# A merged eight-turn pipeline: the order on the tensor and vector engines, and the last output matmuls taken into the last turn

## The chip, the core and the metric

The kernel runs on one core of a Trainium2 chip. The metric is the device time of one execution in microseconds (us). Engines are named as in the profile: PE (matmul), PEld (its weight load), DVE (vector), ACT (scalar), POOL (GpSimd), SP (issues the DMAs).

## The reference, cut to what matters

`x` has 8 batches of 512 positions with 128 channels. Four layers follow each other, each as `x = x + layer(layernorm(x))`: windowed attention, a gated recurrence ("ffn"), a mixing layer ("attn_b"), and the ffn again with the same weights.

```python
# mixing layer: k, v, r are matmuls of x mixed with the position before it; then over positions
wkv_t = (e1 * aa + e2 * v_t) / (e1 * bb + e2 + 1e-09)
aa, bb, pp = e1b * aa + e2b * v_t, e1b * bb + e2b, p2
out = (sigmoid(r) * wkv) @ W_o.T
# ffn: the recurrence runs over the 8 batches, its state c is 512 x 128
c = f * c + i * g          # f, i sigmoid, g tanh of x_b @ w.T + c @ u.T + bias
h = tanh(x_b @ wo.T + c_final @ uo.T + bo)     # for every batch, after the last step
```

## The kernel before, in words

Channels lie on the 128 partitions, a batch is a tile of 512 columns. Attention takes the first 1200 us of the span and is not touched. The first ffn's recurrence follows it. What the change touches is the block after that, `mix_and_second_pass` (L1334): the first ffn's outputs, the norm of the mixing layer, the mixing layer, the norm of the second ffn and its recurrence run as one pipeline of 15 turns. `turns()` (L1383) gives in turn j the batch that each of eight stages works on, stage n on batch j - n (so stages begin in turn n and end in turn n + 7). Each engine has its own hand-written order of instructions within a turn, and semaphores join them. The stages:

- b0: `h`, two matmuls on PE (L1404, L1405), tanh on ACT (L1478), added to x on POOL (L1537).
- b1: norm of the mixing layer (`TurnNorm`, L1296): `centre` on PE (L298), square and copy on ACT (L303, L1311), `sums`, eight one-column matmul passes on PE (L308), which wait for that copy; `guard` on DVE (L314), `root` on POOL (L319), `diag` on ACT (L1320), `spread_out` on PE (L1325), `scale` on DVE (L1331).
- b2: keys and values on PE (L1396 and L1397, four passes each of k and v), copy of v on ACT (L1488); on DVE the running maximum (L1601) and the two arguments d2 and d1 (L1606, L1609); on ACT their relus and exponentials (L1498 to L1502).
- b3: r on PE, exponentials (L1468 to L1472) and the gate's tanh (L1508) on ACT, products on POOL (L1533, L1543, L1551, L1556), on DVE the scans of bb and aa (L1572, L1617), the denominator (L1582, L1596) and its reciprocal (L1624).
- b4: ratio and gate on DVE (L1587, L1590), the out matmul on PE (L1447). b5: out added to x on DVE (L1577).
- b6: norm of the second ffn, the same lines as b1. b7: a step of the second recurrence in two halves of 256 columns: input and state matmuls on PE (L1194, L1202), three tanh on ACT (L1249), three products on DVE (L1275 to L1281).

Orders that the change meets, within one turn before it:

```
PE : h, centre b1, centre b6, k, v, sums b1, step half 0, sums b6, r, step half 1, spread b1, spread b6, out
DVE: scan bb, add out, denominator, ratio, gate, guard b1, denominator + e2, maximum, d2, d1, guard b6,
     scan aa, products half 0, reciprocal, scale b1, products half 1, scale b6
ACT: exponentials b3, tanh h, squares and copies, copy v, diag b1, tanh half 0, relus and exponentials b2,
     gate tanh, diag b6, tanh half 1
```

After the 15 turns PE runs for all 8 batches one `wo` matmul of 512 columns (L1453), then one state matmul of 512 columns (L1456). ACT's tanh (L1517) and DVE's add (L1633) follow batch by batch, with two output buffers, so that the tanh of batch b waits for the add of batch b - 2. SP stores each batch as it is added (L1639).

Of the kernel before, what the change touches and what calls it, by code (L numbers as in the profile page):

```python
# [27 lines left out]
B, T = 8, 512  # L28
# [11 lines left out]
PAD = W  # L40
# [1293 lines left out]
def mix_and_second_pass(m, ff, out_dram):  # L1334
# [4 lines left out]
    nc, sem, psum, x, xn, col, scratch = (m[k] for k in ("nc", "sem", "psum", "x", "xn", "col", "scratch"))  # L1339
# [16 lines left out]
    def norm_in(tag, bank):  # L1356
        buffers = {"square": [scratch(T, "band")], "diagonal": [scratch(T, "band")], "small": [scratch(8, "band")]}
        return TurnNorm(m, tag, psum[:, bank, :], buffers)

    norm, norm4 = norm_in("norm3", 1), norm_in("norm4", 5)  # L1360
    gate_pass = GatePass(m, ff, "ffn2", ff.state2, banks=(6, 6), norm=norm4)
# [18 lines left out]
    last_z, last_tanh, last_added = sem("ffn2_out_z"), sem("ffn2_out_tanh"), sem("ffn2_out_added")  # L1380
# [7 lines left out]
    with nc.Block() as block:  # L1388
        @block.tensor
        def _(pe):  # L1390
            def step(b, k):
                gate_pass.inputs(pe, b, k)
                gate_pass.recur(pe, b, k)

            def mixed(bank, n, b):
                pe.matmul(bank, now_w[n], xn[:, b, PAD:], start=True, stop=False)  # L1396
                return pe.matmul(bank, before_w[n], xn[:, b, PAD - 1:TP - 1], start=False, stop=True)  # L1397

            for b0, b1, b2, b3, b4, b5, b6, b7 in turns():
                if b0 is not None:  # L1400
                    b = b0
                    if b:
                        pe.wait_ge(h_done, b)
                    pe.matmul(h_ps, col("wo"), xn[:, b, PAD:], start=True, stop=False)  # L1404
                    pe.matmul(h_ps, ff.rec[3], ff.state[B % 2], start=False, stop=True).then_inc(hz, 1)  # L1405
                if b1 is not None:
                    pe.wait_ge(h_added, b1 + 1)
                    norm.centre(pe, b1)
                if b6 is not None:
                    pe.wait_ge(out_added, b6 + 1)  # L1410
                    norm4.centre(pe, b6)
                if b2 is not None:
                    b = b2
                    pe.wait_ge(norm.scaled, b + 1)
                    if b == 0:
                        pe.wait_ge(weights_mixed, 6)
                    else:
                        pe.wait_ge(d1_done, b)
                    mixed(k_ps, 0, b).then_inc(k_done, 1)
                    if b:  # L1420
                        pe.wait_ge(v_copied, b)
                    mixed(v_ps, 1, b).then_inc(v_done, 1)
                if b1 is not None:
                    norm.sums(pe, b1)
                if b7 is not None:
                    step(b7, 0)
                if b6 is not None:
                    norm4.sums(pe, b6)
                if b3 is not None:
                    b = b3  # L1430
                    if b >= 2:

                        pe.wait_ge(out_added, b - 1)
                    mixed(r_ps, 2, b).then_inc(r_done, 1)
                if b7 is not None:
                    step(b7, 1)
                if b1 is not None:
                    norm.spread_out(pe, b1)
                if b6 is not None:
                    norm4.spread_out(pe, b6)  # L1440
                if b4 is not None:
                    b = b4
                    pe.wait_ge(gated, b + 1)
                    pe.wait_ge(gate_done, min(b + 2, B))
                    if b == B - 1:
                        pe.wait_ge(out_added, b)
                    pe.matmul(o_ps, ff.ro, gate[b % 2], start=True, stop=True).then_inc(out_done, 1)  # L1447


            for b in range(B):  # L1450
                if b == 6:
                    pe.wait_ge(gate_pass.gated, 6 * B)
                pe.matmul(psum[:, b, :], col("wo"), xn[:, b, PAD:], start=True, stop=False, skip_group_check=True)  # L1453
            pe.wait_ge(gate_pass.stepped, 2 * B)
            for b in range(B):
                pe.matmul(psum[:, b, :], ff.rec[3], ff.state2[B % 2], start=False, stop=True,  # L1456
                          skip_group_check=True).then_inc(last_z, 1)

        @block.scalar
        def _(act):  # L1460
# [98 lines left out]
        def _(dve):  # L1559
# [8 lines left out]
            for b0, b1, b2, b3, b4, b5, b6, b7 in turns():  # L1568
                if b3 is not None:
                    b, k = b3, b3 % 2  # L1570
                    dve.wait_ge(exp_b, 2 * b + 2)
                    dve.tensor_tensor_scan(bb[k][:, 1:T + 1], e1b[k], e2b[k], 0.0, ALU.mult,  # L1572
                                           ALU.add).then_inc(bb_done, 1)
                if b5 is not None:
                    b = b5
                    dve.wait_ge(out_done, b + 1)
                    dve.tensor_tensor(x[:, b, :], x[:, b, :], o_ps, ALU.add).then_inc(out_added, 1)  # L1577
                if b3 is not None:
                    b, k = b3, b3 % 2
                    dve.wait_ge(exp_r, 2 * b + 2)  # L1580
                    dve.wait_ge(bb_done, b + 1)
                    dve.tensor_tensor(den[k], e1[k], bb[k][:, 0:T], ALU.mult).then_inc(den_done, 1)  # L1582
                if b4 is not None:
                    b, k = b4, b4 % 2
                    dve.wait_ge(num_done, b + 1)
                    dve.wait_ge(inverted, b + 1)
                    dve.tensor_tensor(num[k], num[k], den[k], ALU.mult).then_inc(ratio, 1)  # L1587
                    dve.wait_ge(ratio, b + 1)
                    dve.wait_ge(gate_done, b + 1)
                    dve.scalar_tensor_tensor(gate[k], gate[k], 1.0, num[k], ALU.add, ALU.mult).then_inc(gated, 1)  # L1590
                if b1 is not None:
                    norm.guard(dve, b1)
                if b3 is not None:
                    b, k = b3, b3 % 2
                    dve.wait_ge(den_done, 2 * b + 1)
                    dve.scalar_tensor_tensor(den[k], e2[k], 1.0e-9, den[k], ALU.add, ALU.add).then_inc(den_done, 1)  # L1596
                if b2 is not None:
                    b, k = b2, b2 % 2
                    old, new = pp[k][:, 0:T], pp[k][:, 1:T + 1]
                    dve.wait_ge(k_done, b + 1)  # L1600
                    dve.tensor_tensor_scan(new, col("td").broadcast_to([128, T]), k_ps, NEG_INF, ALU.add,  # L1601
                                           ALU.max).then_inc(maximum, 1)
                    dve.wait_ge(maximum, b + 1)
                    if b:
                        dve.wait_ge(args_r, 2 * b)
                    dve.scalar_tensor_tensor(d2, k_ps, col("tf"), old, ALU.add, ALU.subtract).then_inc(d2_done, 1)  # L1606
                    if b:
                        dve.wait_ge(args_b, 2 * b)
                    dve.scalar_tensor_tensor(d1, old, col("td"), k_ps, ALU.add, ALU.subtract).then_inc(d1_done, 1)  # L1609
                if b6 is not None:  # L1610
                    norm4.guard(dve, b6)
                if b3 is not None:
                    b, k = b3, b3 % 2
                    dve.wait_ge(ev_done, b + 1)
                    if b >= 2:
                        dve.wait_ge(part1_done, b - 1)
                    dve.tensor_tensor_scan(aa[k][:, 1:T + 1], e1b[k], ev, 0.0, ALU.mult,  # L1617
                                           ALU.add).then_inc(aa_done, 1)
                if b7 is not None:
                    gate_pass.products(dve, b7, 0)  # L1620
                if b3 is not None:
                    b, k = b3, b3 % 2
                    dve.wait_ge(den_done, 2 * b + 2)
                    dve.reciprocal(den[k], den[k]).then_inc(inverted, 1)  # L1624
                if b1 is not None:
                    norm.scale(dve, b1)
                if b7 is not None:
                    gate_pass.products(dve, b7, 1)
                if b6 is not None:
                    norm4.scale(dve, b6)  # L1630
# [81 lines left out]
```

## Time and profile before

| | us |
|---|---|
| median of 3 runs | 1435.34 |
| lowest and highest of them | 1434.82, 1445.29 |
| the profiled execution, its own time | 1438.44 |
| its span, first to last instruction | 1436.6 |
| the merged pipeline in it, 1223.46 to the end | 213.1 |

Times in the rows are us from the start of the span. A turn is named by its j. By the first PE instruction after the out matmul of the turn before, turns 2 to 14 begin at 1235.85, 1249.35, 1262.39, 1281.14, 1297.71, 1317.87, 1336.26, 1354.49, 1370.26, 1382.62, 1392.56, 1402.49 and 1412.34. In turns 3 to 6, b1 and b3 are there and b7 is not. PEclk is the granted clock of TensorE, 1.00 for 2.4 GHz and 0.50 for 1.2 GHz.

### The profile page before, as it was taken

What the parts mean: (1) busy time and instruction counts of PE and PEld (TensorE: products, weight loads), DVE (VectorE), ACT (ScalarE), POOL (GpSimd) and SP (SyncE); (2) the same over time, 40 slices, a digit from 0 to 9 for tenths busy, and PEclk for the clock granted to TensorE, in tenths of its full rate; (3) what the DMA queues carried; (4) which work ended last, traced back from release to release, by engine and by line L of the source; (5) the groups of instructions that cost most, each with busy time, mean ns of one, the idle gap of its engine ahead of it and who ended that gap; (6) DMA issues with size and microseconds to landing.
All of it is one profiled execution on the core that took longest, in us unless ns stands there. A gap on an engine that the chain in (4) does not pass through costs nothing. (4 is left out here: it accounts for less than half of the span.)

```text
span 1436.6 us, 21069 instructions
## 1 busy us (share of the span) xinstructions
PE 1120.8 (78%) x8022; PEld 463.7 (32%) x8022; DVE 1174.2 (82%) x1345; ACT 1170.1 (81%) x939; POOL 1140.8 (79%) x602
## 2 busy tenths in 40 slices
PE   6777866697688759876975887598778879778987
PEld 3223201133123313221321233133223767334564
DVE  5666879898989989898989898898999854276963
ACT  1878899999999999999999999999998423355753
POOL 5998999999999999999999999999997001254430
PEclk8889988999889999998999899999979979898999
DMA  2233451144215313511542153126215300000001
GB/s 85 37 63 63 89 125 46 31 102 91 50 35 131 65 43 68 126 47 30 127 95 51 34 126 67 46 42 152 69 25 109 77 10 0 0 1 0 1 1 59
DMA packets 191605, 86.77 MB, mean 60 GB/s; under 512 B 177552, under 2 KB 178576, under 8 KB 188688
## 3 DMA queue, kind: packets, MB, share of 16 engines
q1 hardware_dynamic: 191312, 84.37, 26.4%
q8 instruction: 64, 1.05, 0.3%
q0 software_dynamic: 192, 1.05, 0.3%
q14 instruction: 37, 0.30, 0.1%
HBM read 45.26 MB, written 40.11 MB: 59 GB/s over the span
## 5 line engine op out<-in xcount | busy, mean ns | idle before, releaser
L979 POOL TENSOR_TENSOR diff<-table 128x976 f32<-128x976 f32 (+15 forms) x512 | 1034.1, 2064 | 37.8 <-PE psum L581 24.9
L712 ACT ACTIVATE diff<-diff,posb 128x1952 f32<-128x1952 f32 (+15 forms) x512 | 934.3, 1904 | 20.5 <-DVE diff L878 18.1
L581 PE MATMUL psum<-diff,outw 128*32 128x512 f32 (+15 forms) x4096 | 566.1, 629 | 182.6 <-ACT diff L712 182.1
L878 DVE TENSOR_TENSOR diff<-table,psum 128x976 f32<-128x976 f32 (+15 forms) x512 | 577.5, 1150 | 44.7 <-PE psum L581 44.5
L581 PEld LDWEIGHTS psum<-diff,outw 128*32 128x32 f32 x4096 | 85.0, 112 | 374.5 <-ACT diff L712 346.1
L498 PEld LDWEIGHTS psum<-weights,band 128*128 128x128 f32 x512 | 96.7, 237 | 204.9 <-issue 147.2
L498 PE MATMUL psum<-weights,band 128*128 128x128 f32 x512 | 133.0, 353 | 36.7 <-DVE side L826 26.5
L743 DVE COPY stage<-psum 128x512 f32<-128x512 f32 x128 | 87.7, 685 | 24.8 <-PE psum L581 24.7
L826 DVE COPY side<-psum 128x512 f32<-128x512 f32 x112 | 76.3, 682 | 7.1 <-PE psum L498 7.0
L319 POOL TENSOR_TENSOR diff<-diff,weights 128x4 f32<-128x4 f32 x8 | 8.6, 1086 | 89.5 <-DVE diff L314 89.5
L319 POOL TENSOR_TENSOR band<-band,weights 128x4 f32<-128x4 f32 x16 | 23.1, 1442 | 65.9 <-DVE band L314 65.9
L519 PEld LDWEIGHTS psum<-side,value 128*8 128x8 f32 x2048 | 56.6, 105 | 35.8 <-issue 33.0
L519 PE MATMUL psum<-side,value 128*8 128x64 f32 x2048 | 65.8, 287 | 1.3 <-ACT side L686 1.2
L1249 ACT ACTIVATE diff<-psum,table 128x256 f32<-128x256 f32 x96 | 38.1, 472 | 31.6 <-PE psum L1202 30.9
L542 PE MATMUL psum<-xn,comb 128*128 128x512 f32 x92 | 58.2, 724 | 1.9 <-PEq L181 1.9
L578 PE MATMUL psum<-mask_rows,mask_sel 4*128 4x64 bf16 x128 | 25.9, 202 | 42.9 <-ACT diff L712 42.5
L777 DVE TENSOR_REDUCE stat<-band 128x16 f32<-128x1024 f32 x28 | 55.3, 1976 | 0.0
L1194 PE MATMUL psum<-xn,table 128*128 128x256 f32 x192 | 48.7, 394 | 2.9 <-DVE xn L1331 1.5
L578 PEld LDWEIGHTS psum<-mask_rows,mask_sel 4*128 4x128 bf16 x128 | 11.8, 92 | 111.5 <-ACT diff L712 102.6
L1202 PE MATMUL psum<-diff,table 128*128 128x256 f32 x192 | 47.1, 383 | 0.0
L298 PE MATMUL psum<-residual,weights 128*128 128x512 f32 x64 | 38.3, 702 | 9.7 <-DVE xn L1331 9.7
L314 DVE TENSOR_SCALAR band<-psum 128x4 f32<-128x4 f32 x16 | 2.6, 161 | 49.9 <-PE psum L308 49.9
(153 smaller groups left out, 1204.9 us busy)
## 6 DMA issues: line engine op xcount, KB each, us to landing
logit_scratch<-stage SPq DMA_DIRECT2D x512, 64.0 KB, 2.0
band<-logit_scratch SPq DMA_DIRECT2D x56, 256.0 KB, 5.0
table<-logit_scratch SPq DMA_DIRECT2D x32, 192.0 KB, 3.9
value_scratch<-side SPq DMA_DIRECT2D x64, 64.0 KB, 2.0
residual<-logit_scratch SPq DMA_DIRECT2D x16, 256.0 KB, 4.7
value<-value_scratch SPq DMA_DIRECT2D x8, 512.0 KB, 3.7
xn<-logit_scratch SPq DMA_DIRECT2D x16, 256.0 KB, 4.8
residual<-xT SPq DMA_DIRECT2D x2, 1024.0 KB, 8.0
```

The source lines that it names most:

```text
L498: mm = pe.transpose(turn_ps[:, g % 2, k * 128:(k + 1) * 128], band[:, W - 1 - i:3 * W - 1 - i, i], col("ident"))
L519: mm = pe.matmul(weighed_ps(v, b)[32 * h:32 * h + HS, tc * W:(tc + 1) * W], value[:, b * TC + tc, h * HS:(h + 1) * HS], bandT[:, :, r], st ...
L542: return pe.matmul(bank, comb[:, u % HG, :], xn[:, u // HG * BU + b, PAD:], start=True, stop=True)
L581: mm = pe.matmul(logit_ps[32 * b:32 * b + 32, q % 2, t0:], outw[:, d, :], diff[:, (SLOTS * u + s) % RING, b, t0:], start=False, stop=(d == ...
L712: act.activation(v, v, ACT.Gelu, bias=posb[:, s:s + 1]).then_inc(gelu_done, 1)
L743: dve.tensor_copy(stage[:, q % 2, :], logit_ps[:, q % 2, :]).then_inc(staged, 1)
L777: dve.tensor_reduce(sums[:, i], wpart[:, :, i].rearrange("p w i -> p i w"), AX_X, ALU.add).then_inc(summed, 1)
L826: dve.tensor_copy(flat(bandT[:, 4 * g:4 * g + 4, :]), turn_ps[:, g % 2, :]).then_inc(turned_out, 1)
L878: dve.tensor_tensor(diff[:, n % RING, 0:nb, t0:], table[:, u % 2, 0:nb, PAD + t0 - s:TP - s], own_ps[u % 2][:, :, t0:], ALU.subtract).then ...
L979: pool.tensor_tensor(diff[:, n % RING, nb:, t0:], table[:, u % 2, nb:, PAD + t0 - s:TP - s], table[:, u % 2, nb:, PAD + t0:], ALU.subtract ...
L1194: pe.matmul(self.zbank[k][g], self.m["col"](name), self.m["xn"][:, b, PAD + k * self.HALF:PAD + (k + 1) * self.HALF], start=(g != 1), stop ...
L1202: mm = pe.matmul(self.zbank[k][g], self.ff.rec[g], self.state[b % 2][:, self.half(k)], start=False, stop=True, skip_group_check=True)
```

## The change

Four parts, all in `mix_and_second_pass`:

1. PE: `norm.sums(b1)` stands between the k and the v matmuls, no longer behind v.
2. DVE: where there is no b7, `norm.scale(b1)` stands ahead of the reciprocal; where there is one, behind it as before.
3. PE: in the last turn, where only b7 works, the `wo` matmuls of batches 0 to 2 stand ahead of the first half's step, those of 3 to 5 ahead of the second half's.
4. PE: the state matmul of each output is cut into two of 256 columns. After the turns come first halves for batches 0 to 5, the `wo` matmul and first half of 6 and 7, then the second halves of all 8.

```diff
+            def last_input(b):
+                if b == 5:
+                    pe.wait_ge(norm4.scaled, B)
+                pe.matmul(psum[:, b, :], col("wo"), xn[:, b, PAD:], start=True, stop=False, skip_group_check=True)
+            def last_state(b, k):
+                h = gate_pass.half(k)
+                return pe.matmul(psum[:, b, h], ff.rec[3], ff.state2[B % 2][:, h], start=False, stop=True,
+                                 skip_group_check=True)
...
                     mixed(k_ps, 0, b).then_inc(k_done, 1)
+                if b1 is not None:
+                    norm.sums(pe, b1)
+                if b2 is not None:
+                    b = b2
                     if b:
                         pe.wait_ge(v_copied, b)
                     mixed(v_ps, 1, b).then_inc(v_done, 1)
-                if b1 is not None:
-                    norm.sums(pe, b1)
+                if b7 == B - 1:
+                    for b in range(3):
+                        last_input(b)
                 if b7 is not None:
                     step(b7, 0)
...
+                if b7 == B - 1:
+                    for b in range(3, 6):
+                        last_input(b)
                 if b7 is not None:
                     step(b7, 1)
...
-            for b in range(B):
-                if b == 6:
-                    pe.wait_ge(gate_pass.gated, 6 * B)
-                pe.matmul(psum[:, b, :], col("wo"), xn[:, b, PAD:], start=True, stop=False, skip_group_check=True)
+            pe.wait_ge(gate_pass.stepped, 2 * B - 1)
+            for b in range(6):
+                last_state(b, 0)
+            pe.wait_ge(gate_pass.gated, 6 * B)
+            for b in range(6, B):
+                last_input(b)
+                last_state(b, 0)
             pe.wait_ge(gate_pass.stepped, 2 * B)
             for b in range(B):
-                pe.matmul(psum[:, b, :], ff.rec[3], ff.state2[B % 2], start=False, stop=True,
-                          skip_group_check=True).then_inc(last_z, 1)
+                last_state(b, 1).then_inc(last_z, 1)
...
+                if b1 is not None and b7 is None:
+                    norm.scale(dve, b1)
                 if b3 is not None:
                     b, k = b3, b3 % 2
                     dve.wait_ge(den_done, 2 * b + 2)
                     dve.reciprocal(den[k], den[k]).then_inc(inverted, 1)
-                if b1 is not None:
+                if b1 is not None and b7 is not None:
                     norm.scale(dve, b1)
```

## Rows read from the trace of the kernel before

**Rows 1.** Waits, 1223 to 1437: who <- for whom, us in total, times, longest.

```profile
DVE band L314 <- PE psum L308: 49.9, 14, 8.1
```

**Rows 2.** Chain that ended last, in order of time, turn 6: start, us, what.

```profile
1303.10 0.86 PE psum L1396 x2
...
1306.54 0.80 PE psum L308 x8
...
1310.73 0.63 ACT band L1498
...
1313.39 1.18 ACT band L1320 x4
...
1316.37 1.71 PE psum L1447 x2
```

**Rows 3.** Timeline of ACT, turn 6: copy of v, then diag of b1.

```profile
1306.57 0.58 ACT L1488 COPY side<-psum 128x512 f32<-128x512 f32 x1 [2.24 <-PE psum L1397]
1309.03 1.28 ACT L1320 ACTIVATE band<-weights,band 128x128 f32<-128x128 f32 x4 [1.87 <-POOL band L319]
```

**Rows 4.** Timeline of DVE, turns 4, 5, 8 (in brackets: idle before, releaser).

```profile
1266.05 0.63 DVE L1331 TENSOR_TENSOR xn<-xn,psum 128x512 f32<-128x512 f32 x1
...
1268.19 1.50 DVE L1582 TENSOR_TENSOR band<-band,side 128x512 f32<-128x512 f32 x1
1269.62 1.75 DVE L1587 TENSOR_TENSOR band<-band 128x512 f32<-128x512 f32 x1
...
1273.88 0.16 DVE L314 TENSOR_SCALAR band<-psum 128x4 f32<-128x4 f32 x1 [1.78 <-PE psum L308]
...
1289.69 0.16 DVE L314 TENSOR_SCALAR band<-psum 128x4 f32<-128x4 f32 x1 [3.77 <-PE psum L308]
...
1339.83 0.68 DVE L1582 TENSOR_TENSOR band<-band,side 128x512 f32<-128x512 f32 x1
...
1346.40 0.16 DVE L314 TENSOR_SCALAR band<-psum 128x4 f32<-128x4 f32 x1 [0.15 <-PE psum L308]
```

**Rows 5.** Timeline of PE, turns 4, 5, 6 and 11: instructions behind idle time.

```profile
1266.83 1.71 PE L298 MATMUL psum<-residual,weights 128*128 128x512 f32 x2 [2.56 <-DVE xn L1331]
...
1295.87 2.05 PE L1447 MATMUL psum<-side,table 128*128 128x512 f32 x2 [2.05 <-ACT side L1508]
...
1314.61 1.76 PE L1325 MATMUL psum<-band,weights 128*128 128x512 f32 x2 [3.13 <-ACT band L1320]
...
1382.62 1.10 PE L298 MATMUL psum<-residual,weights 128*128 128x512 f32 x2 [1.76 <-DVE xn L1331]
```

**Rows 6.** Windows: stretch, length, busy us (x) of PE, PEld, DVE, ACT, POOL; PEclk.

```profile
1246.70:1318.38 71.68, 57.15 (x133) 25.43 (x134) 51.77 (x55) 40.50 (x85) 34.88 (x26) 0.83 0.00 1
...
1294.49:1301.31 6.82, 5.44 (x7) 2.38 (x8) 6.79 (x7) 3.31 (x7) 3.33 (x3) 0.50 0.00 0
...
1317.87:1336.26 18.39, 18.39 (x67) 11.42 (x66) 12.89 (x19) 11.93 (x28) 9.52 (x7) 0.99 0.00 1
...
1318.38:1436.60 118.22, 104.20 (x386) 66.60 (x384) 76.40 (x118) 61.59 (x142) 34.06 (x25) 1.00 0.05 18
```

**Rows 7.** Turn 14: timeline of PE, chain, timelines of ACT, DVE; output DMAs.

```profile
1412.34 1.56 PE L1194 MATMUL psum<-xn,table 128*128 128x256 f32 x6 [1.49 <-DVE xn L1331]
...
1416.15 1.53 PE L1194 MATMUL psum<-xn,table 128*128 128x256 f32 x6 [0.95 <-ACT diff L1249]
...
1418.98 6.87 PE psum L1453 x16
...
1426.74 0.69 ACT L1517 ACTIVATE table<-psum,weights 128x512 f32<-128x512 f32 x1 [6.96 <-PE psum L1456]
...
1427.46 0.69 DVE L1633 TENSOR_TENSOR residual<-residual,table 128x512 f32<-128x512 f32 x1 [6.76 <-ACT table L1517]
...
1432.75 0.69 ACT L1517 ACTIVATE table<-psum,weights 128x512 f32<-128x512 f32 x1 [0.17 <-PE psum L1456]
...
outT<-residual SPq DMA_DIRECT2D x8, 256.0 KB, 2.1
```

## Prediction, made before the changed kernel ran

> **What bounds the kernel now.** I read the list of waits first, then the chain that ended last turn by turn, then the timelines of the turns and the windows with the granted clock. No engine is full over the pipeline. Each turn is a ring through four engines, and the longest wait in it is DVE's for the sums of b1: 49.9 us over 14 turns [rows 1]. In turn 6 the reader sees why: k starts at 1303.10, v follows, and the sums come only at 1306.54; from their end the chain goes over DVE to the first relu (1310.73), over ACT to diag b6 (1313.39) and over spread b6 to out at 1316.37, which starts the next turn [rows 2]. So v's four passes (1306.54 less 1304.82, where k's end, = 1.72) stand on the ring though nothing on it needs v. Three places are led by something else. In turn 4 DVE idles only 1.78 before the guard, and the ops ahead of it are stretched [rows 4]. In turn 7 PE is busy 18.39 of 18.39 us [rows 6], so order can't shorten it. In turn 8 DVE's only idle behind the first guard is 0.15, at guard b6, which waits for PE [rows 4]. Turns 9 to 13 have no b1 and aren't changed.
>
> The clock is the second thing to see. From 1246.70 to 1318.38 the mean granted clock is 0.83 [rows 6], that is (1 - 0.83) x 2 x 71.68 = 24 us at the lower level, in five stretches; the one from 1294.49 on had 5.44 us of PE work in it at 0.50 [rows 6], so it cost some 2.7. PE had idled 2.05 us shortly after its start, and 3.13 before the stretch of turn 7; an idle of 1.76 in turn 11 was followed by no fall [rows 5, 6].
>
> **Part 1, sums ahead of v.** No instruction is added. Sums start 1.72 earlier, if the copy they wait for is there; v and its copy end 0.80 later (the eight passes of the sums, [rows 2]). Behind the sums' wait now stands v, and behind v step, r and the spreads. In turn 6, guard and all of DVE behind it come 1.72 earlier. ACT is the catch: the copy of v goes from 1306.57 to 1307.37 and stands ahead of diag b1; diag could start at 1309.03 - 1.72 = 1307.31 and now starts when the copy has ended, at 1307.95 [rows 3]. It takes 1.28, until 1309.2; the relu, due at 1310.73 - 1.72 = 1309.0, starts there [rows 2, 3]. So the ring gains 1.5 to 1.7; I take 1.6 for turns 5 and 6. Bounds for one turn: 0.8 (where the spread, not the relu, releases the next turn) and 1.72. Turn by turn:
>
> - Turn 2: no b3 work, so the next turn starts behind diag and spread. 0.8.
> - Turn 3: 1.7 for DVE, less part 2's wait (below, 0.35). 1.35.
> - Turn 4: DVE leads; only its idle can go, 1.78 [rows 4]. 1.8. PE then waits longer in this turn than before.
> - Turns 5 and 6: 1.6 each. DVE's idle before the guard of turn 5 was 3.77 [rows 4], enough.
> - Turn 7: PE full, so only DVE's lateness at its end goes. 0.3, bounds 0 and 0.6.
> - Turn 8: the guard comes up to 1.1 sooner, but DVE waits at guard b6 for it. 0, bounds 0 and 0.15.
>
> Together 7.45.
>
> **Part 2, scale ahead of the reciprocal, turns 3 to 6.** In turn 4 PE idled 2.56 for a scale that stood behind the reciprocal [rows 4, 5]. That wait goes, centre and k of turn 4 come sooner by it, and sums then wait for ACT's copy instead. It pays nothing of its own: turn 4 is DVE's, and DVE does the same two ops in the other order. What it can cost: scale waits for spread b1 with the reciprocal and the next turn's bb scan queued behind it, at most 0.35 in turn 3 by the shifted times, up to about 0.9 more where the spread runs at the lower clock (1.76 against 0.86 for two passes, [rows 2, 5]). I charge 0.35, in turn 3; in turns 4 to 6 the idle before the guard covers it. The other end, a gain of the whole 2.56, would need a DVE that is not late in turn 4.
>
> **Parts 3 and 4, the end.** A `wo` matmul takes 6.87 / 8 = 0.86 [rows 7]. Three of them (2.58) go into an idle of 1.49 before the first half's step: it starts 1.09 late. Three more go into an idle of 0.95: 1.63 more. So the steps end 2.7 later than 1418.98, at 1421.7 [rows 7]. Then come six first halves at 0.43 each (half of 0.86; PE passes of 256 columns already run at half the price in the steps, [rows 7]), 2.58, and the `wo` and first halves of 6 and 7, again 2.58: 1426.9. The tanh of ACT and the products on DVE that the second halves wait for, 2.7 later too, are long done by then. The first output's second half ends at 1427.3, so the first tanh starts some 0.55 later than before (1426.74). From there outputs no longer come at PE's pace of 0.86 but at that of ACT and DVE: with two buffers a pair takes tanh 0.72 (1426.74 to 1427.46), add 0.69 and a few hundredths, 1.46 in all [rows 7]. Seven outputs after the first take 3 x 1.46 + 0.6 = 5.0 in place of 6.01. So the last tanh starts at 1432.3, against 1432.75: gain 0.45. The store of the last batch behind it is as long as before or a little longer, since 256 KB every 0.73 us is more than every 0.86; it took 2.1 to land [rows 7]. On the other side, if PE's idle is a little longer than the rows show (a matmul's recorded end has some 0.2 of tail), the gain is 0.9. I take 0.6, bounds 0 and 1.0.
>
> **Clock.** Order alone gives 7.45 + 0.6 = 8.0. It also changes PE's idle times. Between v and the spread of turn 2 it shrinks; in turn 5 the two idles of together 3.3 become about 2.1; in turn 6 the 3.13 becomes about 2.1. These lie between the 1.76 that had no fall and the 2.05 to 3.13 that had one [rows 5], so some of the falls should go: at 2.7 for turn 3, 2.7 for turn 6 and 1.4 for turn 7 (half, a shorter stretch), 6.8 in all. Against it, turn 4 gets an idle of some 3 us in front of its spread (PE early, DVE leading), so the stretch that follows may last twice as long: up to 1.7 lost. I take 2.4, a third of 6.8; bounds -1.7 and 6.8.
>
> Sum: 8.0 + 2.4 = 10.4. For the profiled execution that is 1438.44 - 10.4 = 1428.0; its time outside the span, 1.8, stays. The median of the runs is 3.1 lower, and I forecast that: 1435.34 - 10.4 = **1424.9**.
>
> A page bears on turn 4. There the denominator and the ratio took 1.50 and 1.75 where the same line took 0.68 in turn 8 [rows 4], each beside a POOL op, 1.9 us together. The Trainium skill, "SBUF — State Buffer", section "Who interferes with whom", says that a DVE op with two SBUF inputs and a GpSimd op that reads SBUF lock each other out, the later one waiting for the whole of the other. The rows agree. By that rule each shift of DVE against POOL can make such pairs or undo them; one pair more in a turn that DVE leads would take the sum from 10.4 to 8.5, one pair fewer to 12.3.
>
> **Rivals.**
>
> *The clock stays up.* All three falls go. Gain 8.0 + 6.8 - 0.85 (half of turn 5's possible loss) = 14, time 1421.4. For it: the idles shrink everywhere but in turn 4. Against it: they stay around 2 us, and the lower level has come after 2.05.
>
> *DVE leads more turns.* The guard comes sooner in turn 5, so DVE's idle there falls from 3.77 to 3.77 - 1.72 = 2.05. One more pair of collisions (1.9), the scale's wait for a spread at the lower clock (0.9) and the scale itself (0.6) make 3.4: 1.3 lost in turn 5 and 0.9 in turn 4. With the clock's loss of 1.7 and none of its gains: 8.0 - 2.2 - 1.7 = 4.1, time 1431.2. For it: turn 4 is like this already. Against it: turn 6 has more idle to spend.
>
> *Slower: the lower clock in turns that PE fills.* Turns 7 and 8 ran at the upper level and PE has nothing to spare in them [rows 6]. If turn 7 starts at the lower level and stays there through both (36.6 us), they take up to 18.3 more: 1424.9 + 18.3 = 1443. It decides from a little over 20 us at the lower level on; below that the order's gain is larger. Against it: 118 us from 1318.38 on at 1.00 [rows 6], and PE without idle in turn 7.
>
> *It doesn't do what it says.* If the sums stood waiting for ACT's copy in every turn, v and all behind would be late for nothing. In turn 6 k ends at 1304.82 and the copy would have to be later than that; I find it earlier there in all turns but 4, where DVE leads anyway. No time of its own.
>
> **How the numbers follow.** Forecast 0.52 (own range 1420 to 1429), clock stays up 0.21, DVE leads more 0.22, slower 0.05. The range of 8 in 10 reaches into the second and third: 1417 to 1433. Faster or slower by over 1% (14.35 us, about what a measurement of this kernel tells from no change) means below 1421.0 or above 1449.7. Faster: most of the second case's better half and a little of the first, 0.17. Slower: half of the fourth, 0.03. Within 1%: 0.80.
>
> **What would show it.** Right: on DVE's timeline the guards of turns 5 and 6 come about 1.7 sooner after k's start, and out's start follows by 1.6; turn 7 is as long as its PE work; the scale of turn 3 precedes the reciprocal and PE's 2.56 wait is gone, with DVE without idle before the guard of turn 4; the last eight tanh come every 0.73, not 0.86. DVE's 49.9 for the sums falls by some 10. Wrong: granted clock below 1.00 in turns 7 to 13; diag b1 waiting for v's copy by more than 0.7; the first tanh of the outputs later than 1 us against the end of the turns; a guard in turn 5 without idle before it.

## The result, and the profile after

The changed kernel ran at 1426.54 us (median of 21), the kernel before beside it at 1440.12 (median of 21); the ratio is 0.9929, interval 0.9906 to 0.9952. That is 10.2 us of 1435.34 less (6.9 to 13.5), within 1% and clear of noise. The ratio is not the quotient of the two medians: these lie 13.6 apart (0.9906, the end of the interval). The forecast was 10.4 less. The sum was right; its two terms were not, as the experiments show, and their errors cancel.

Waits over the merged pipeline after the change (who <- for whom, us in total, times, longest):

```profile
DVE band L314 <- PE psum L308: 32.3, 11, 6.5
```

The wait that the prediction began with has fallen from 49.9 to 32.3 [rows 1], by 17.6 and not by "some 10". Where the time went is read best turn by turn, from the start of one turn to the next. From turn 2 on the pipeline took 200.8 us before (1235.85 to 1436.6) and takes 186.7 after:

| stretch | before | after | gain | forecast, order alone |
|---|---|---|---|---|
| turn 2 | 13.50 | 11.80 | 1.70 | 0.8 |
| turn 3 | 13.04 | 10.41 | 2.63 | 1.35 |
| turn 4 | 18.75 | 17.29 | 1.46 | 1.8 |
| turn 5 | 16.57 | 13.52 | 3.05 | 1.6 |
| turn 6 | 20.16 | 15.89 | 4.27 | 1.6 |
| turn 7, to its out | 17.53 | 17.27 | 0.26 | 0.3 |
| turn 8, out to out | 16.93 | 16.94 | 0.0 | 0 |
| rest | 84.31 | 83.59 | 0.72 | 0.6 |

Turns 7 and 8 and the end came out as forecast. Turns 2, 3, 5 and 6 gained 1.9 to 2.7 times the order's forecast. The windows of the changed kernel (length, busy us of PE, PEld, DVE, ACT, POOL, then PEclk) say what was added there; they run from the end of turn 2 to the last outputs:

```profile
1249.76:1273.51 23.75, 20.14 (x57) 9.17 (x58) 19.39 (x20) 15.54 (x33) 14.80 (x10) 1.00 0.00 1
1273.51:1280.34 6.83, 5.64 (x7) 2.03 (x8) 6.27 (x5) 4.75 (x9) 3.77 (x3) 0.50 0.00 0
1280.34:1423.70 143.36, 127.06 (x472) 81.03 (x471) 104.33 (x147) 80.20 (x182) 52.64 (x38) 1.00 0.03 13
```

Of the 24 us at 0.50 from 1246.70 on [rows 6] one stretch of 6.83 is left, in turns 4 and 5, where the prediction had put a new idle of PE. (Another of 6.83 begins in turn 1 and reaches into turn 2, in both kernels.) The other falls are gone: in this profile the first rival (the clock stays up) is what happened to the clock. The gain of 14.1 is also near that rival's 14, but not by its terms, as the experiments show.

ACT's timeline of turn 6 answers to [rows 3]: the copy of v, then diag b1 right behind it, with no wait for POOL any more. The first relu (at 1302.12) still waits 0.42 for d1.

```profile
1299.90 0.59 ACT L1509 COPY side<-psum 128x512 f32<-128x512 f32 x1 [3.13 <-PE psum L1408]
1300.42 1.28 ACT L1320 ACTIVATE band<-weights,band 128x128 f32<-128x128 f32 x4
```

DVE's timeline of turns 3 and 4 and of turn 6 answers to [rows 4]. In turn 3 the scale (L1331) now precedes the reciprocal. In turns 4 and 6 denominator (L1603, 1.50 and 1.46) and ratio (L1608) are stretched beside POOL, and the guard (L314) follows the gate with no idle: DVE leads both turns, not turn 4 alone. In turn 5 it is the gate that took 1.65 for 0.69, and the guard still waited 0.74.

```profile
1261.33 0.69 DVE L1331 TENSOR_TENSOR xn<-xn,psum 128x512 f32<-128x512 f32 x1
1261.94 3.35 DVE L1647 RECIPROCAL band<-band 128x512 f32<-128x512 f32 x1
...
1266.58 1.50 DVE L1603 TENSOR_TENSOR band<-band,side 128x512 f32<-128x512 f32 x1
1268.01 1.75 DVE L1608 TENSOR_TENSOR band<-band 128x512 f32<-128x512 f32 x1
...
1270.40 0.15 DVE L314 TENSOR_SCALAR band<-psum 128x4 f32<-128x4 f32 x1
...
1284.65 0.16 DVE L314 TENSOR_SCALAR band<-psum 128x4 f32<-128x4 f32 x1 [0.74 <-PE psum L308]
...
1296.36 1.75 DVE L1608 TENSOR_TENSOR band<-band 128x512 f32<-128x512 f32 x1
...
1298.76 0.15 DVE L314 TENSOR_SCALAR band<-psum 128x4 f32<-128x4 f32 x1
...
1336.10 0.16 DVE L314 TENSOR_SCALAR band<-psum 128x4 f32<-128x4 f32 x1 [1.49 <-PE psum L308]
```

The last row is guard b6 of turn 8. It waits 1.49 for PE where it waited 0.15 [rows 4]: what the first guard gained there was given back in the same turn, as forecast.

PE's idle times in turns 4 to 6, to set beside [rows 5]: the 2.56 for the scale is gone, and 2.29 in front of the spread of turn 4 has come.

```profile
1273.39 1.99 PE L1325 MATMUL psum<-band,weights 128*128 128x512 f32 x2 [2.29 <-ACT band L1320]
1276.58 2.05 PE L1466 MATMUL psum<-side,table 128*128 128x512 f32 x2 [1.19 <-ACT side L1529]
1306.01 1.12 PE L1325 MATMUL psum<-band,weights 128*128 128x512 f32 x2 [2.68 <-ACT band L1320]
```

The end, against [rows 7]: three `wo` matmuls stand ahead of each half's step, and the last outputs come in pairs every 1.51 us (two tanh, L1538), 0.75 for one and no longer 0.86.

```profile
1416.54 1.27 ACT L1538 ACTIVATE table<-psum,weights 128x512 f32<-128x512 f32 x2 [4.83 <-PE psum L1403]
1418.05 1.29 ACT L1538 ACTIVATE table<-psum,weights 128x512 f32<-128x512 f32 x2 [0.24 <-DVE residual L1656]
```

### The profile page after: what moved, and what is told of

Same layout as the page of the kernel before. It is cut to its first block and busy times, and to the rows that moved or that the text cites. A ratio compares the mean times of both kernels' runs of the same rounds, so it can differ in the third digit from the quotient of the medians.

```text
span 1425.6 us, 21101 instructions
## 1 busy us (share of the span) xinstructions
PE 1117.8 (78%) x8038; PEld 464.8 (33%) x8038; DVE 1175.6 (82%) x1345; ACT 1170.1 (82%) x939; POOL 1143.6 (80%) x602
## 5 line engine op out<-in xcount | busy, mean ns | idle before, releaser
L581 PE MATMUL psum<-diff,outw 128*32 128x512 f32 (+15 forms) x4096 | 569.9, 633 | 182.8 <-ACT diff L712 182.2
L1194 PEld LDWEIGHTS psum<-xn,table 128*128 128x128 f32 x192 | 36.8, 196 | 13.2 <-issue 7.8
```

What stands on the lines that cost most here:

```text
L581: mm = pe.matmul(logit_ps[32 * b:32 * b + 32, q % 2, t0:], outw[:, d, :], diff[:, (SLOTS * u + s) % RING, b, t0:], start=False, stop=(d == ...
L1194: pe.matmul(self.zbank[k][g], self.m["col"](name), self.m["xn"][:, b, PAD + k * self.HALF:PAD + (k + 1) * self.HALF], start=(g != 1), stop ...
```

## The experiments

Two facts about reading them. In the profiles the merged pipeline starts anywhere from 1214.8 (second run below) to 1232.9 us (first run), after code that is the same in all of them; the profiled runs differ by these 18 us before the pipeline has begun. From turn 2 to the end the changed kernel took the same time in both of its profiles. So each run is given by its ratio, and by the length from turn 2 on in its profile ("from turn 2": 200.8 before, 186.7 after).

The other: in every profile the stretch at 0.50 that begins in turn 1 reaches into turn 2, and by where it ends there k of turn 2 starts 4.04 to 4.58 us into the turn. Two lengths from turn 2 on can differ by 0.5 for that alone. Where it matters, the length from k of turn 2 on is given too: 196.2 before (k at 1240.43), 182.2 after (1243.42), 14.0 less.

**First four: one part each.**

```diff
 # e1: part 1 alone (kernel before)
+                if b1 is not None:
+                    norm.sums(pe, b1)        # now between k and v
 # e2: part 2 alone (kernel before): scale ahead of the reciprocal where b7 is None
 # e3: parts 3 and 4 alone: sums and scale back in their old places in the changed kernel
 # e4: changed kernel without part 2
-                if b1 is not None and b7 is None:
-                    norm.scale(dve, b1)
```

Expected of sums alone: 

> The kernel before with part 1 alone (sums ahead of v). Theory (the order on PE makes the gain, directly and by the clock that then stays up): 8 to 11 us faster than before, ratio 0.993 to 0.995; guards of turns 5 and 6 some 1.7 us sooner after k's start. Rival (the scale ahead of the reciprocal makes the gain, by PE's 2.56 us wait in turn 4): 0 to 3 us, ratio 0.998 to 1.000.

Of the scale alone: 

> The kernel before with part 2 alone (scale ahead of the reciprocal where there is no b7). Theory: only DVE's 1.78 us idle in turn 4 can go and the stretch at the lower clock there, 1 to 3 us faster, ratio 0.998 to 0.9995. Rival (this part makes the gain): 7 us or more, ratio under 0.9955.

Of the end alone: 

> The kernel before with parts 3 and 4 alone (wo matmuls in the last turn, state matmul in halves). Theory: 0.6 us faster, 0 to 1.0, not to be told from 1 by the times; in the profile the last turn and the end are 24.26 - 0.6 long and the last tanh come every 0.73 us. Rival (PE's idle in the last turn is worth its whole 2.4 us): 2 us or more, seen as a last tanh that starts 2 us sooner after the last spread.

Of the change without the scale: 

> The changed kernel without part 2 (scale behind the reciprocal everywhere). Theory: part 2 pays nothing once the sums are early, since DVE leads turn 4; within 2 us of the changed kernel, ratio to before 0.992 to 0.994. Rival (the two parts need each other): 4 us or more slower than the changed kernel, ratio 0.9955 or more.

| | ratio (interval) | from turn 2 |
|---|---|---|
| e1, sums | 0.9936 (0.9911 to 0.9962) | 189.4 |
| e2, scale | 1.0014 (0.9995 to 1.0033) | 200.1 |
| e3, end | 0.9994 (0.9967 to 1.0021) | 196.4 |
| e4, all but scale | 0.9921 (0.9893 to 0.9950) | 188.6 |

Sums ahead of v carry nearly the whole gain by themselves. The clock did not stay up with them, as the theory had it: three stretches of 3.41 at 0.50 are left behind turn 2 in e1's profile. The scale alone gives nothing that can be told; the 1 to 3 us of its theory are not seen. The end alone gives 84.31 - 83.57 = 0.74 behind turn 8, against 0.6 forecast.

Most of the rest of e3's 4.4 lies in turns 5 and 6 (1.1 and 1.8), which it doesn't touch. It runs the order of the kernel before up to turn 13, but one stretch of 6.83 at 0.50 is missing, the one that begins at 1294.49 in [rows 6]. The out matmul of turn 5 waits the same 2.05 for the gate as in [rows 5], behind the same 1.21 in front of the spread, and runs at the upper clock:

```profile
1293.09 1.10 PE L1464 MATMUL psum<-side,table 128*128 128x512 f32 x2 [2.05 <-ACT side L1527]
```

So the clock of the kernel before is not fixed by its order, and its 200.8 is one case. From k of turn 2 on, e3 took 192.3; with its 0.7 at the end put back that is 193.0 for the old order, where the first profile has 196.2. Set against e3 the change gives 193.0 - 182.2 = 10.8, not 14.0.

Without the scale (e4) the ratio is where the changed kernel's is; in the profile turn 4 is 0.7 shorter (16.61) but turns 5 to 7 are 1.3, 1.1 and 0.6 longer, with stretches of 3.41 at 0.50 from 1290.96 and from 1308.03 that the changed kernel doesn't have. So in these profiles part 2 trades a little of DVE's time in turn 4 for PE time behind it, and the sum is too small for the runs to tell.

**Next: hold the clock.** Matmuls that nothing reads were put into PE's idle times, in both kernels, to see the order at an equal clock.

```diff
+            def fill(place, turn):
+                for _ in range(FILL_PE.get((place, turn), 0)):
+                    pe.matmul(psum[:, 7, :], col("ones_w"), m["pack"][:, 0:T], start=True, stop=True)
...
+                fill("spread", j)
                 if b1 is not None:
                     norm.spread_out(pe, b1)
+                fill("out", j)
```

In the changed kernel: 

> The changed kernel with nine extra matmuls on PE that nothing reads, of constant data, in the idle times of turns 1, 2, 4, 5 and 6 (in front of the spread and of out). Theory (the clock is the second part of the gain, and the stretch at 0.50 in turns 4 and 5 is the cost of PE's new idle there): granted clock 1.00 from turn 2 or 3 on, the merged pipeline 2 to 4 us shorter than the changed kernel's 199.1. Rival (the lower clock is beside the path, or the extra matmuls stand in front of the spread): as long as the changed kernel's or 1 to 2 us longer.

In the kernel before: 

> The kernel before with sixteen extra matmuls on PE that nothing reads, in its idle times of turns 1 to 6, in front of spread and out. Theory: granted clock mostly 1.00 from turn 3 on, the merged pipeline 4 to 7 us shorter than 213.2, thus 206 to 209; and against the changed kernel with such matmuls the difference is the order alone, 8 us. Rival (the clock pays nothing): 213 or more.

And with two more in turn 4, in front of the centre: 

> The kernel before with the sixteen extra matmuls and two more in front of the centre of turn 4, where PE waits 2.56 us for the scale. Theory: the last stretch at the lower clock behind turn 1 goes, and with it 0.5 to 1.5 us of 203.8; what is then left against the changed kernel with extra matmuls (198.7) is the order alone at an equal clock, 3.5 to 5 us, not 8. Rival (that stretch lay beside the path, DVE leading): 203.8 again, and the order is worth 5 us.

| | ratio (interval) | from turn 2 |
|---|---|---|
| e5, changed kernel, clock held | 0.9902 (0.9866 to 0.9939) | 186.3 |
| e6, kernel before, clock held but for turn 4 | 0.9929 (0.9902 to 0.9956) | 191.4 |
| e11, kernel before, clock held | 0.9943 (0.9920 to 0.9967) | 189.6 |

The windows of 60 us from the start of turn 3 in e5 and in e11 show the clock that was asked for, 1.00 in both.

```profile
1249.54:1309.54 60.00, 53.73 (x151) 24.67 (x150) 56.35 (x56) 39.46 (x84) 37.17 (x27) 1.00 0.00 1
```

```profile
1246.02:1306.02 60.00, 56.54 (x158) 26.01 (x157) 54.11 (x52) 38.74 (x81) 36.42 (x26) 1.00 0.00 1
```

The kernel before, with nothing but work for PE that is thrown away, became 200.8 - 189.6 = 11.2 us shorter (10.8 from k of turn 2 on); by the ratios, 0.9943 and 0.9929, that is about as much as the change itself gave. The extra matmuls did not stand in the way: behind each group of them in turns 3 to 6 PE still waited for another engine, 0.34 to 0.84 us in e11 and 0.56 to 1.20 in e5. (e11's whole pipeline was 203.6, like e6's 203.8, but it began at the lower clock, and its turn 0 was 1.6 us longer; from turn 2 on the extra two matmuls saved 1.8, 1.6 of it in turn 4.) The theories had the sizes wrong: e6 was shorter than its 206 to 209, and e5's whole pipeline, 198.7 against 199.1, is nearer its rival.

What the order is worth at an equal clock is 189.6 - 186.3 = 3.3 from turn 2 on, not 8.0: by turns 2 to 6 it is 0.30, 0.55, 0.53, 0.19 and 1.04, and 0.7 at the end. Turn 2's 0.30 is not at an equal clock, since k starts 4.17 us into it in e11 and 4.58 in e5; from k on it is 8.00 - 7.30 = 0.70. With that the order is worth 185.4 - 181.7 = 3.7. In the kernel before at 1.00 the guard of turn 5 comes right behind the gate, where it idled 3.77 before [rows 4]:

```profile
1280.88 0.16 DVE L314 TENSOR_SCALAR band<-psum 128x4 f32<-128x4 f32 x1
```

In turn 4 the idle of 1.78 is gone as well, and in turn 6, 0.96 is left of 5.78: at 1.00 the sums are hardly late for DVE, without any change of order. For the changed kernel holding the clock saved 0.4 from turn 2 on: turn 4 became 0.9 shorter, turn 5 lost 0.4 of it, as denominator and ratio then met POOL in that turn as well (1.58 and 1.75).

**Is the clock of the first profile chance?** 

> The changed kernel again, for a second profile. Theory: its idle times of some 2 us let the clock fall in some executions and not in others, so the merged pipeline lies between 198.7 (none behind turn 1, as with the extra matmuls) and 205, with one to three stretches at 0.50. Rival (the clock of the first profile, one stretch, belongs to the order): one stretch, 199 us.

It ran at 1430.12 us. From turn 2 on it took 186.69 (186.71 the first time), with the same turns within 0.02 and the same single stretch at 0.50. The 2.7 us between the two runs lie ahead of the pipeline, which starts at 1226.53 in one and 1229.24 in the other. For this pair the rival was right. That the pattern belongs to the order alone is not shown, and e3 speaks against it: the old order had five stretches in one profile and four in the other. Where the pattern repeated, the stretch that begins in turn 1 also lay alike against the work: it began 2.95 and 2.92 us ahead of turn 2 in the two profiles of the changed kernel, 3.68 and 3.67 in e1 and e4, which have the same order up to turn 13 and the same three stretches; but 2.80 in the kernel before and 3.64 in e3. Whether that decides was not tested.

**Who stretches DVE.** In turns 4 and 6 POOL's add of h and its first product run beside DVE's denominator and ratio. POOL's root was put ahead of the two, and as it waits for the guard, they now run behind it:

```diff
+                if b1 is not None and b4 is not None:
+                    norm.root(pool, b1)
                 if b0 is not None:
                     b = b0
                     pool.wait_ge(h_done, b + 1)
...
-                if b1 is not None:
+                if b1 is not None and b4 is None:
                     norm.root(pool, b1)
```

> The changed kernel with POOL's root of b1 ahead of the add of h and of the first product, from turn 4 on, so that these two no longer run beside DVE's denominator and ratio. Theory (turns 4 and 6 are led by DVE, stretched by POOL): denominator and ratio back to 0.68 us each, guard of turn 4 some 2 us and of turn 6 some 0.7 us sooner, the merged pipeline 2 to 3 us shorter than 199.1 at an equal clock, ratio to before 0.990 to 0.992. Rival (the stretch costs nothing on the path, or comes back behind the guard where POOL is then late with its second product): as long as the changed kernel's, or longer.

The ratio is 0.9903 (0.9869 to 0.9937), from turn 2 on 182.4: 4.3 less than the changed kernel, 3.9 less than it with the clock held (3.7 from k of turn 2 on). The ratio alone does not tell it from either of them (0.9929, 0.9902). DVE's rows of its turn 4, to set beside those above:

```profile
1266.97 0.69 DVE L1605 TENSOR_TENSOR band<-band,side 128x512 f32<-128x512 f32 x1
1267.58 0.68 DVE L1610 TENSOR_TENSOR band<-band 128x512 f32<-128x512 f32 x1
```

1.50 and 1.75 have become 0.69 and 0.68, and turn 4 went from 17.29 (16.37 with the clock held) to 14.46. A part comes back behind the guard: the scan of aa (L1640) takes 1.94 in turn 4, beside the product that was moved, where it took 1.22 in the changed kernel. The Trainium skill, "SBUF — State Buffer", section "Who interferes with whom", gives the cause as a lock that the two engines share for such operands; these rows agree with it.

**Together, and each in the other order.** With root first and seven extra matmuls: 

> The changed kernel with POOL's root first and seven extra matmuls in PE's idle times of turns 1, 2, 4, 5 and 6. Theory: the two add up in the median, since the root saves DVE time (3.9 us at equal clock) and the matmuls keep the clock up in runs where it would fall; merged pipeline 194 to 195 as with the root alone, in which the clock had stayed up, and ratio to before 0.987 to 0.990. Rival (the shorter idle of the root-first order already keeps the clock up): the same ratio as the root alone, 0.9903.

That without part 2: 

> The same without part 2 (scale behind the reciprocal everywhere). Theory: with POOL's stretch gone DVE no longer leads turn 4, so part 2's 2.56 us wait of PE in turn 4 comes back on the path in part: 0.5 to 1.5 us longer. Rival (part 2 is worth nothing or costs DVE's wait for the spread): equal, or up to 1 us shorter.

Root first in the order before, with the extra matmuls of e6: 

> The kernel before with the sixteen extra matmuls and POOL's root first. Theory (the stretch by POOL costs only where the sums are early): in turns 4 and 6 of this order DVE waits 1.67 and 0.95 us for the sums, so at an equal clock the merged pipeline is 203 to 204, as with the extra matmuls alone (203.8), 0 to 1 us shorter. Rival (POOL's stretch is a cost of its own): 3 us or more shorter, 201 or less.

| | ratio (interval) | from turn 2 |
|---|---|---|
| e8, changed, root first, clock held | 0.9892 (0.9864 to 0.9919) | 182.1 |
| e9, e8 without part 2, clock held but for turn 4 | 0.9899 (0.9878 to 0.9921) | 184.6 |
| e10, before, root first, clock held but for turn 4 | 0.9927 (0.9899 to 0.9954) | 192.6 |

e8 has the lowest ratio of all; that it beats the root alone (0.9903) isn't shown. e9 against e8 gives part 2 its price in the profile once POOL is out of the way: 2.4 us, of which 2.15 in turn 4 (16.63 against 14.48), more than the 0.5 to 1.5 expected. PE's rows of e9 show the wait for the scale that is back, and behind it the clock: from 1266.24 on, 3.41 us of this turn ran at 0.50, and the two halves of k took 1.84 and 1.92 where they took 1.02 each in e8, which has no such stretch.

```profile
1265.24 1.10 PE L298 MATMUL psum<-residual,weights 128*128 128x512 f32 x2 [2.20 <-DVE xn L1331]
1266.18 1.84 PE L1414 MATMUL psum<-xn,side 128*128 128x512 f32 x2
```

How much of the 2.15 is the wait and how much the clock was not separated, and the ratios (0.9899, 0.9892) don't tell the two kernels apart.

e10 shows the other side: in the old order, root first is no gain (192.6 against 191.4), as DVE only waits longer for the sums, 3.50 us in its turn 4:

```profile
1266.19 0.16 DVE L314 TENSOR_SCALAR band<-psum 128x4 f32<-128x4 f32 x1 [3.50 <-PE psum L308]
```

## Why the prediction was right or wrong

- The sum (10.4 of 1435.34, time 1424.9) was right within the interval, and so was its sign's cause: e1 shows that moving the sums is what does it. That the size came out is in good part luck: the order's term was 4.3 too high, the clock's too low by 4.7 to 7.9.
- The two terms failed in opposite ways. "Order alone gives 8.0" was too much: 3.7 at an equal clock. "I take 2.4" (a little over the third of 6.8 that it is said to be) for the clock was too little: between the two profiles it is 14.0 - 3.7 = 10.3, and 10.8 - 3.7 = 7.1 with e3's clock for the old order. By the ratios the same split can't be taken as finely; there 0.9943 (clock alone) and 0.9929 (the change) lie within each other's intervals.
- The step behind the first miss is the shift by 1.6 to 1.8 of turns 4 to 6. I shifted a trace in which PE was late in these turns because it ran at 0.50. With the clock up, PE is early and DVE leads (the guards of e11 above), so 1.7 us of PE order are worth little: 0.53, 0.19 and 1.04. In turn 3 the forecast of 1.35 was more than PE idled there at all, which is the 1.21 in this row of the kernel before; at an equal clock the turn gave 0.55.

```profile
1261.43 1.12 PE L1325 MATMUL psum<-band,weights 128*128 128x512 f32 x2 [1.21 <-ACT band L1320]
```

- The rival *DVE leads more turns* named this and was right about the mechanism, in turn 6 more than in turn 5; it only didn't decide the time, since the clock moved the other way.
- The step behind the second miss is "a third of 6.8". All of the falls between turns 2 and 7 went but the one that I had foreseen as longer; that one is 6.83 long and costs 0.9 in turn 4 (17.29 against 16.37 in e5). I had also let the stretch of turn 4 in the kernel before count for nothing, as DVE leads there; e11 against e6 gives it 1.6 (16.91 against 18.49 in turn 4). Its ground, that an idle of 1.76 had no fall and those of 2.05 to 3.13 had one, does not hold either: the fall at 1294.49 came 0.7 us into that idle of 2.05, and in e3 the same idle had none. And I treated order and clock as two terms to be added: they act on the same wait.
- "It pays nothing of its own" for part 2 holds for the time (e2, e4). That it is worth 2.4 as soon as DVE is not stretched (e9) is near its upper bound of 2.56, on the condition that the text named; but a part of the 2.4 is a stretch at 0.50, which that bound left out.
- Turn 7 (0.3, measured 0.26), turn 8 (0, measured 0) and the end (0.6, measured 0.72 to 0.74) stood. In the end two errors of the working cancel: against the out matmul of turn 8 the first tanh is 0.09 late and not 0.55, as the steps end 2.2 later and not 2.7, and the seven outputs behind it take 5.1 and not 5.0 (6.01 before).
- Turn 2 (0.8, measured 0.70 from k on in e5 against e11) stood too; most of the rest of the 1.70 was the spread at the upper clock (1.13 where it took 2.08).
- The rival *Slower* had its price wrong: turns 7 and 8 hold 35.2 us of PE work (18.39 and 16.81), which would take as much again at the lower level, not 18.3. The clock stayed at 1.00 in turns 7 and 8, so nothing came of it.

What stays open: how much of the runs' gain is the clock. The profiles say 10.3 of 14.0, or 7.1 of 10.8 with e3's clock, but they are single executions, and the ratio's interval is 6.6 us wide. What decides the pattern of the clock is open too. And whether the code ahead of the pipeline, with its 18 us of spread, can be held as well was not tried.

## What to carry to other kernels

When engines pass work around in a ring, a wait that one engine has on PE can make PE idle in its turn, and where the clock falls with it, the trace of before shows PE late for a reason that the edit itself takes away: work out an edit at both clock levels, not by a shift. Idle on PE can be filled with matmuls that nobody reads to find out which share is clock; here that alone gave as much as the reordering. And when a wait is taken from an engine that has little idle left, look at once at what stretches that engine: one POOL instruction moved was worth as much as the order at an equal clock (3.7 us each, in the profiles). And one profile is one case of the clock: take a second of the kernel before as well.

## What the runs showed of the hardware that was not expected

Sixteen and eighteen matmuls without use made the kernel before some 0.7 and 0.6% faster (0.9929, 0.9943); with eighteen the granted clock was 1.00 in the 60 us from turn 3 on, where 24 us at 0.50 had lain between 1246.70 and 1318.38. The granted clock repeated in the two profiles of the changed kernel, with one stretch of 6.8 us in turns 4 and 5; it did not in the two profiles of the old order (five stretches in the kernel before, four in e3). In the changed kernel an idle of 2.68 in front of the spread of turn 6 was followed by no fall, and 2.29 in turn 4 by one; in the kernel before, a fall came with 3.13, and another during an idle of 2.05 that had none in e3. So the length of one idle alone doesn't tell it. And POOL's stretch on DVE moves with the order: taken from denominator and ratio (1.50 and 1.75 to 0.69 and 0.68), a part of it went to the scan of aa (1.22 to 1.94).
